# Users of a shared PSUM bank moved inside TensorE's slot of an attention kernel, the other engines' order with them

### What does this kernel compute?

```python
def reference(x, W_Q, W_K, W_V, W_O, b_Q, b_K, b_V, b_O, Wq, routers, leaf_keys, leaf_values, Wout_w, Wout_b):
    xn = layernorm(x)                                   # per token, eps 1e-5
    Q = einsum('hmd,bsm->bshd', W_Q, xn) + b_Q          # K and V likewise
    QK = where(causal, -inf, einsum('bqhd,bkhd->bhqk', Q, K))
    soft = softmax(QK / sqrt(64))
    attn = einsum('em,bqe->bqm', W_O, heads_joined(einsum('bhqk,bkhd->bqhd', soft, V))) + b_O
    gate = sigmoid((xn @ Wq.T) @ routers.T)             # 255 inner nodes
    leaf_prob = product over the 8 levels of g or 1 - g # 256 leaves
    ffn = (leaf_prob @ leaf_values) @ Wout_w.T + Wout_b
    return x + attn + ffn
```

### What was edited?

On TensorE the second transpose of probabilities, the transpose of the leaves, the logits and values in `ps_x` change places, and the projection of pair 2q+3 moves from the middle to the end of the slot (in slots n = 2 it stays ahead of the transpose of x, which moves ahead of the output projection). VectorE and ScalarE take their work in an order to match: on VectorE the split of the transposed x moves from slot n = 3 into slot n = 2, and on ScalarE keeping the projection of pair 2q+3 stays ahead of the second half of the exponentials of pair 2q+1, now behind the second `keep_transposed`. No instruction is added or taken away, and the loops keep their lengths.

```diff
--- before.py
+++ after.py
@@ -39,7 +39,7 @@
     QUADS = PAIRS // 2
     VH = E // QUADS
     SLOTS = BATCH * QUADS
-    FIRST, FIRST_ROW = -1, 2
+    FIRST, FIRST_ROW, ROWS = -1, 2, 2
     T_LAG, V_LAG, O_LAG = 2, 3, 4
     LAST = SLOTS + O_LAG
     PBUF, TBUF, LBUF = 8, 4, 4
@@ -500,26 +500,29 @@
                     scores(2 * q + 1, turn)
                 if is_quad(q - V_LAG):
                     attend(q - V_LAG, 1, turn)
-                if n == 0 and is_row(b - 2):
-                    transpose_out(b - 2, turn)
                 if is_quad(q + 1):
                     project(2 * q + 2, turn)
                 if is_quad(q - T_LAG):
                     transpose_probabilities(2 * (q - T_LAG), turn)
-                    transpose_probabilities(2 * (q - T_LAG) + 1, turn)
+                if n == 0 and is_row(b - 1):
+                    transpose_leaves(b - 1, turn)
+                if n == 0 and is_row(b - 2):
+                    transpose_out(b - 2, turn)
                 if q == 0:
                     make_lw()
                     values(0, 0, None)
-                if n == 0 and is_row(b - 1):
-                    transpose_leaves(b - 1, turn)
                 if n == 1 and is_row(b):
                     gate_logits(b, turn)
                 if n == 2 and is_row(b):
                     values(b, 3, turn)
                 if n == 3 and 0 < b + 1 < BATCH:
                     values(b + 1, 0, turn)
-                if is_quad(q + 1):
+                if is_quad(q - T_LAG):
+                    transpose_probabilities(2 * (q - T_LAG) + 1, turn)
+                if n == 2 and is_quad(q + 1):
                     project(2 * q + 3, turn)
+                if n == 2 and is_row(b + 1):
+                    transpose_x(b + 1, turn)
                 if n == 3 and is_row(b - 1):
                     leaves_out(b - 1, turn)
                 if is_quad(q - O_LAG):
@@ -528,8 +531,8 @@
                     values(b, 1, turn)
                 if n == 1 and is_row(b):
                     values(b, 2, turn)
-                if n == 2 and is_row(b + 1):
-                    transpose_x(b + 1, turn)
+                if n != 2 and is_quad(q + 1):
+                    project(2 * q + 3, turn)
 
             pe.wait_ge(ident_made, 1)
             transpose_weights(0)
@@ -652,45 +655,47 @@
 
             def slot(q, turn):
                 b, n = q // QUADS, q % QUADS
-                if n == 3 and 0 < b + 1 < BATCH:
-                    split_xt(b + 1, turn)
                 if is_quad(q):
                     mask_scores(2 * q, turn)
-                if is_quad(q - 1):
-                    invert_totals(2 * q - 1, turn)
-                if is_quad(q):
                     mask_scores(2 * q + 1, turn)
                 if is_quad(q - V_LAG):
                     split_attended(q - V_LAG, 1, turn)
+                if is_quad(q - 1):
+                    invert_totals(2 * q - 1, turn)
+                if is_quad(q - V_LAG):
+                    round_attended(q - V_LAG, turn)
+                if is_quad(q - T_LAG):
+                    keep_transposed(2 * (q - T_LAG), turn)
                 if n == 0 and is_row(b - 2):
                     finish(b - 2, turn)
-                if is_quad(q - T_LAG):
-                    keep_transposed(2 * (q - T_LAG), turn)
-                    keep_transposed(2 * (q - T_LAG) + 1, turn)
+                if n == 0 and is_row(b - 1):
+                    split_leaves(b - 1, turn)
                 if q == 0:
                     split_weights(wv_hi[:], wv_lo[:], wv_f[:], wv_rounded, wv_split)
+                if is_quad(q - V_LAG):
+                    split_attended(q - V_LAG, 0, turn)
+                if q == 0:
                     keep_values(0, 0, None)
-                if n == 0 and is_row(b - 1):
-                    split_leaves(b - 1, turn)
                 if n == 2 and is_row(b):
                     keep_values(b, 3, turn)
                 if n == 3 and 0 < b + 1 < BATCH:
                     keep_values(b + 1, 0, turn)
-                if is_quad(q - V_LAG):
-                    round_attended(q - V_LAG, turn)
-                    split_attended(q - V_LAG, 0, turn)
+                if is_quad(q - T_LAG):
+                    keep_transposed(2 * (q - T_LAG) + 1, turn)
                 if is_quad(q):
                     invert_totals(2 * q, turn)
+                if n == 2 and is_row(b + 1):
+                    split_xt(b + 1, turn)
+                if n < 2 and is_row(b):
+                    keep_values(b, n + 1, turn)
                 if n == 0 and is_row(b + 1) and is_row(b):
                     row_stats(b + 1, turn)
                 if n == 1 and is_row(b + 1):
                     normalize(b + 1, turn)
-                if n < 2 and is_row(b):
-                    keep_values(b, n + 1, turn)
+                if q == 0:
+                    split_out_weights()
                 if q == 1:
                     split_leaf_weights()
-                if q == 0:
-                    split_out_weights()
 
             V.memset(rt[:, NODES:LEAVES], 0.0)
             V.memset(ones[:], 1.0).then_inc(const_set, 1)
@@ -704,7 +709,7 @@
             split_projection_weights(3)
             split_weights(rw_hi[:], rw_lo[:], ps_w[:, 0:LEAVES], rw_rounded, rw_split)
             dve.wait_ge(mask_made, 1)
-            run(dve, slot, 2)
+            run(dve, slot, ROWS)
 
         @block.scalar
         def _(act):
@@ -789,23 +794,26 @@
                     round_attended(q - V_LAG, turn)
                 if is_quad(q):
                     exponentials(2 * q, 1, turn)
+                if n == 0 and is_row(b - 1):
+                    round_leaves(b - 1, turn)
                 if is_quad(q + 1):
                     keep_projected(2 * q + 2, turn)
                 if is_quad(q - T_LAG):
                     keep_transposed(2 * (q - T_LAG), turn)
-                    keep_transposed(2 * (q - T_LAG) + 1, turn)
-                if n == 0 and is_row(b - 1):
-                    round_leaves(b - 1, turn)
                 if n == 1 and is_row(b):
                     gates(b, turn)
                 if is_quad(q):
                     exponentials(2 * q + 1, 0, turn)
-                if is_quad(q + 1):
+                if is_quad(q - T_LAG):
+                    keep_transposed(2 * (q - T_LAG) + 1, turn)
+                if n == 2 and is_quad(q + 1):
+                    keep_projected(2 * q + 3, turn)
+                if n == 3 and is_row(b - 1):
+                    keep_sum(b - 1, turn)
+                if n != 2 and is_quad(q + 1):
                     keep_projected(2 * q + 3, turn)
                 if is_quad(q):
                     exponentials(2 * q + 1, 1, turn)
-                if n == 3 and is_row(b - 1):
-                    keep_sum(b - 1, turn)
                 if q == FIRST:
                     round_value_weights()
                 if q == 0:
@@ -819,7 +827,7 @@
             round_rw()
             act.wait_ge(bias_scaled, 1)
             act.wait_ge(loaded_biases, 2 * 16)
-            run(act, slot, 2)
+            run(act, slot, ROWS)
 
         @block.gpsimd
         def _(pool):
@@ -916,7 +924,7 @@
 
             reciprocal_deviation(0, None)
             make_mask()
-            run(pool, slot, 2)
+            run(pool, slot, ROWS)
 
 
 # ---- launch: one core; the host only lays data out ----
```

### Where does the old version spend its time?

The page is one execution under the profiler, slowest core; times in us unless marked ns, Lnnn a source line. Parts: engine busy times, 40 slices in busy tenths (PEclk is TensorE's granted clock), DMA queues, the critical chain, the costliest instruction groups (busy, mean ns, idle before and its releaser), DMA issues.

```text
span 1062.0 us, 43539 instructions
## 1 busy us (share of the span) xinstructions
PE 987.2 (93%) x14486; PEld 893.2 (84%) x14486; DVE 796.3 (75%) x3405; ACT 844.0 (79%) x3049; POOL 624.9 (59%) x909
## 2 busy tenths in 40 slices
PE   5899999999999999999999999999999999999997
PEld 4788888888888888889889888888888888898896
DVE  4778777777777777777777777777777877777874
ACT  4878877887787787878778787887887878788883
POOL 2666556566655665655656566655556656566653
PEclk9999999999999999999999999999999999999999
DMA  4000000000000000000000000000000000000000
GB/s 129 7 8 13 11 11 5 6 10 10 11 9 7 5 10 11 11 6 10 6 11 10 11 5 6 11 10 11 5 11 5 10 11 11 6 6 9 6 7 11
DMA packets 23504, 12.46 MB, mean 12 GB/s; under 512 B 4592, under 2 KB 22768, under 8 KB 23408
## 3 DMA queue, kind: packets, MB, share of 16 engines
q1 hardware_dynamic: 23408, 11.55, 4.5%
HBM read 7.35 MB, written 4.19 MB: 11 GB/s over the span
## 4 chain that ended last, share of the span: by engine, by line
PE 57%; DVE 16%; issue 15%; ACT 10%; DVEq 1%; DMA 0%; SPq 0%; ACTq 0%
PE ps_s L346 12%; PE ps_x L396 7%; PE ps_s L333 7%; PE ps_t L287 5%; PE ps_o L396 5%; DVE v_sb L627 4%; ACT p_sb L748 4%; PE ps_w L418 4%; PE ps_t L289 3%; PE ps_t L288 3%; PE ps_x L289 3%; PE ps_x L287 3%; DVE at_hi L633 3%; PE ps_x L288 3%; ACT pt_sb L740 2%
## 5 line engine op out<-in xcount | busy, mean ns | idle before, releaser
L855 POOL TENSOR_TENSOR p_sb<-p_sb,inv 128x256 f32<-128x256 f32 (+1 forms) x512 | 413.1, 828 | 400.9 <-DVE inv L578 398.9
L748 ACT ACTIVATE p_sb<-p_sb,low 128x128 f32<-128x128 f32 (+1 forms) x1024 | 456.4, 452 | 142.5 <-DVE low L587 142.4
L587 DVE CUSTOM_DVE_ANT_0 p_sb<-ps_s,mask 128x128 f32<-128x128 f32 (+1 forms) x1024 | 303.7, 353 | 125.1 <-PE ps_s L333 112.6
L396 PE MATMUL ps_x<-pt_sb,v_sb 64*64 64x64 f32 (+2 forms) x2560 | 189.7, 273 | 46.7 <-DVE v_sb L627 26.9
L396 PEld LDWEIGHTS ps_x<-pt_sb,v_sb 64*64 64x64 f32 x2560 | 146.6, 133 | 81.4 <-issue 79.0
L748 ACT ACTIVATION_READ_ACCUMULATOR p_sb<-p_sb,low 128x1 f32 x1024 | 200.6, 196 | 0.0
L346 PE MATMUL ps_s<-ident,p_sb 128*128 128x128 f32 x1536 | 196.5, 274 | 2.4 <-DVE low L587 2.3
L333 PE MATMUL ps_s<-qk 64*64 64x192 f32 (+3 forms) x4096 | 197.0, 304 | 0.3 <-ACT qk L760 0.3
L396 PE MATMUL ps_o<-pt_sb,v_sb 64*64 64x64 f32 (+2 forms) x2560 | 192.5, 274 | 0.8 <-PE ps_o L396 0.8
L346 PEld LDWEIGHTS ps_s<-ident,p_sb 128*128 128x128 f32 x1536 | 169.7, 140 | 12.0 <-issue 5.5
L287 PE MATMUL ps_t<-xt_hi,wqk_hi 128*128 128x256 f32 x512 | 160.4, 313 | 7.0 <-ACT qk L760 7.0
(11 more groups left out here) (89 smaller groups left out, 1752.3 us busy)
## 6 DMA issues: line engine op xcount, KB each, us to landing
xin<-in_x SPq DMA_DIRECT2D x64, 64.0 KB, 2.3
out<-res SPq DMA_DIRECT2D x64, 64.0 KB, 2.1
wqt<-in_wq_t SPq DMA_DIRECT2D x2, 256.0 KB, 3.1
wkt<-in_wk_t SPq DMA_DIRECT2D x2, 256.0 KB, 4.2
wv_f<-in_wv SPq DMA_DIRECT2D x1, 512.0 KB, 6.0
bv_b<-in_bv SPq DMA_DIRECT2D x1, 512.0 KB, 7.3
wo_f<-in_wo SPq DMA_DIRECT2D x1, 512.0 KB, 3.8
lvt<-in_leaf_values_t SPq DMA_DIRECT2D x1, 128.0 KB, 2.7
```

The source lines that it names most:

```text
L396: last = nc.tensor.matmul(ps_at[j][h * DH:(h + 1) * DH, lo:hi], v_sb[keys, k, col:col + DH], pt_sb[(2 * q + j) % TBUF][keys, h, k * P + lo ...
L587: last = V.tensor_tensor_reduce(p_sb[p % PBUF][:, h, lo:hi], ps_s[p % 2][h][:, lo:hi], mask[:, lo:hi], 1.0, MASKED, ALU.add, ALU.min, low[ ...
L748: last = A.activation(p_sb[p % PBUF][:, h, lo:hi], p_sb[p % PBUF][:, h, lo:hi], ACT.Exp, bias=low[p % LBUF][:, h, t:t + 1], scale=-1.0, ac ...
L855: last = G.tensor_tensor(s[:, :, lo:hi], s[:, :, lo:hi], r[:, :, t:t + 1].to_broadcast([P, 2, hi - lo]), ALU.mult)
```

### How long did it take before?

| what | value |
|---|---|
| median of 3 runs | 1066.04 us (1065.49 to 1067.27) |
| profiled execution, its own time | 1063.81 us |
| span of its profile | 1062.0 us |
| TensorE busy | 987.2 us (93%) |
| VectorE busy | 796.3 us (75%) |
| ScalarE busy | 844.0 us (79%) |
| GpSimd busy | 624.9 us (59%) |
| granted TensorE clock | 0.998 of full |

### What happened to the run time?

Run time went down by 5.6%.

The kernel after took 1005.46 us (median of 4 runs, 1003.96 to 1006.19) against 1065.76 us of the kernel before in the same comparison: a ratio of 0.9437, 95% interval 0.9411 to 0.9463. The profiled execution has a span of 1004.4 us, the granted TensorE clock is 0.995 of full (0.998 before), so the clock has no part in it.

The account below looks back on a forecast made before the run. TensorE, busy 93% of the span, was taken as the bound. Sum: 1066 - 50 (waits gained) + 25 (turns) + 4 (new waits) = 1045 us, range 1021 to 1067 us.

Parts of the forecast that it names:

- I take a like pause for ScalarE: Where the two-row loop turns, ScalarE was taken to pause like VectorE's 2.97 us, its first exponentials starting near 4.6 us, not 3.3 us.
- 25 us of loss over the turns: Late exponentials delay the transposed leaves where the two-row loop turns: about 1.8 us lost per turn, 25 us in 14 turns.
- as forecast (1.8 us): ScalarE, waiting for the closing projection, ends its stream about 1.8 us into TensorE's next slot, where it ended 0.7 us in.
- the rest of the sum: The forecast's terms besides the turns: 1066 us before, 50 us gained in TensorE's waits, 4 us lost to new waits.
- the case that ScalarE turns without a pause: At the loop's turn ScalarE goes on without a pause; the time would be about 1020 us, no separate chance given.
- The gain in the slots: On TensorE, nearly all of 46.7 us of waits at the first product into the shared bank, some 3 us more: 50 us.
- 4 us of new waits: In slots without a turn, logits and values come sooner behind the split; small new waits may cost 4 us.
- cover for VectorE's 0.69 us with the values: At the slot's end, about 0.7 us of projection on TensorE runs while VectorE takes 0.69 us for the values.
- The strongest way to the other side: ScalarE's longer pause and lasting lateness cost 4 us per turn, 0.1 us in 96 other slots: 1082 us; no separate chance.

### Why was the prediction wrong?

The forecast was 1045 us, 21 us under the kernel before, in a range of 1021 to 1067 us; measured were 1005.5 us.

**The main cause of the gain.** TensorE no longer stands at slot starts for engines that empty banks: its idle time before the first attended product of a slot fell from 46.7 to 1.7 us, and its slots of a row from 31.53 to 30.18 us, about 41 us over the kernel. Another 19 us come at the 13 turns of VectorE's two-row loop. Neither comes from one edit. The whole change is 60 us faster, TensorE's order alone is 39 us slower (1104.0 us), the other two engines' orders alone 36 us slower (1100.9 us), the closing projection alone 4 us slower; and with only the closing projection taken out (1070.6 us) or only VectorE's order put back (1070.5 us) the whole gain and 5 us more is lost. Each engine empties the bank in time only if it reaches that work when TensorE's order has it ready. What ScalarE's order is worth by itself was not measured.

**The step that failed: "I take a like pause for ScalarE".** The forecast saw that VectorE stands for 3 us at the turn of its loop, took the same for ScalarE, which the change makes end its stream later, and booked 25 us of loss over the turns. In the kernel after, ScalarE ends its stream 1.9 us into TensorE's slot, as forecast (1.8 us), and its next exponentials start at 1.9 to 2.2 us, not at 4.6 us. They start 0.76 us after VectorE's first mask, at every turn of the kernel before and of the kernel after: ScalarE waits there for VectorE and shows no pause of its own. The rows on record before the forecast had this already, VectorE's mask at 531.66 us and ScalarE's exponentials, with VectorE named as what they waited for, at 532.42 us.

Nor was it seen that VectorE's pause was already being paid for: a slot 0 behind a turn took 9.17 us against 7.58 us, 1.59 us more at each of 13 turns. With VectorE's loop alone made four rows long the kernel before took 1056.35 us, 8.8 us less, which shows that this time belongs to VectorE's turn; where ScalarE and GpSimd turned without it, the two slots behind took 0.3 us more. The change moves the end of VectorE's stream from 0.4 to 1.4 us ahead of TensorE's slot. The pause then passes for the most part while TensorE makes the scores that VectorE has to wait for anyway: its first mask starts 1.1 to 1.4 us into the slot, against 1.1 us without a turn, and the turned slot costs 0.10 us more than another. With VectorE's order put back, its stream ended 0.3 us ahead and the turned slot cost 1.63 us more again. A gain of 19 us in place of a loss of 25 us is 44 us, and 1045 - 44 = 1001 us is what the rest of the sum would have given.

The forecast did name the case that ScalarE turns without a pause, at 1020 us, just outside its own range of 1021 to 1067 us. That case came, and the time was still 15 us lower, because it held no gain at VectorE's turns.

**The gain in the slots**, forecast at 50 us less 4 us of new waits, was measured at 41 us. The mechanism was right, the term a little too large. Its reading from idle time alone was loose on both sides: the first attended products of slots 1 to 3 started 1.49, 0.94 and 1.33 us into the slot and now start at 0.6 us; that is 1.96 us per row, or 63 us over 32 rows, and more than the 46.7 us of recorded idle time, probably since a product counts as busy for its modelled length; but what follows takes 0.1 to 0.2 us more per slot, so that 1.35 us per row remain. The Trainium skill says in "Perfetto Trace Analysis", section "Identifying the Most-Contended Engine", that TensorE's matmul busy share is not a good measure of how near a kernel is to its limit, and that the arithmetic done per time and the busy share of the weight loads serve better. Here both shares rose, matmuls from 93% to 98% and weight loads from 84% to 91% of the span; no run here tests which of them tells better what is left.

**What made the closing projection pay.** The forecast told it as cover for VectorE's 0.69 us with the values. That much holds (in slots 1 and 2 the closing projection alone won 0.47 and 0.34 us), but it had overlooked that the projection covered something where it stood: the rounding and the split of the leaves. Moved away alone, it left TensorE waiting 0.90 us for them, and slot 0 grew by 0.97 us. In the whole change, where TensorE transposes the leaves one block earlier and ScalarE and VectorE take them earlier in their streams, slot 0 is at 7.72 us; with VectorE's order put back alone it is at 8.47 us.

**The strongest way to the other side**, that ScalarE's lateness lasts through the row, did not come: its exponentials wait for VectorE less than before (30.8 us in all against 142.4 us), for ScalarE now waits for the projections instead (57.9 us in all against 2.8 us). Nor did it last: without a turn slots 1 to 3 are 0.15 to 0.73 us shorter than before, and slot 0 is 0.14 us longer.

**What stays open** is why ScalarE's turn costs so much less than VectorE's. Work still queued when the last wait of a stream ends seems to hide part of a turn: with VectorE's and ScalarE's orders alone, VectorE had 1.24 us of work from the start of its last instruction that had to wait, in place of 0.51 us before, and stood for 2.4 us in place of 3.0 us. From the start of that instruction to the first mask behind the turn it took 3.7 us there and 3.5 us before. ScalarE in the kernel after needs no more than 1.7 us counted in the same way (from 0.19 to 1.88 us into the slot), all of it filled with work. So queued work by itself does not explain the difference; no run here shows what does.

### What carries over to other kernels?

Where engines share a bank in a fixed order, an order is one choice over all of them: a test of one engine's part alone can come out nearly 4% slower although the whole is 6% faster. Before moving a block of work away from a place, ask which chain it covered there, not only which one it will cover. For loops, compare the slot behind a turn with the same slot elsewhere: the difference is the price of the turn, and it can be hidden by letting the engine that pauses end its stream earlier than the engine that sets the pace. Before giving an engine a pause of its own, read what released it: an idle stretch that ends a fixed time after another engine's instruction is that engine's pause, seen twice.

### What did the runs show of the hardware?

Where VectorE's loop turns, 2.3 to 3.3 us (once 3.5 us) lie between two of its instructions in all eight kernels, also with a loop of four rows (3.0 to 3.5 us). Where its stream ends early this is little more than the wait for scores, 2.54 us in the kernel after without a turn against 2.6 to 2.9 us with one. None of the other engines shows such a pause. ScalarE starts 0.76 us after VectorE's first mask at every turn of every kernel. GpSimd goes on without idle time at its turns in the kernel after. TensorE, whose loop turns at every row, starts its scores at the turn 0.21 us after the start of its last product, as between its other slots.

The Trainium skill, "Runtime: NRT & Kernel Launch", section "Instruction fetch mechanics", says that a taken branch to a target outside the instruction memory's window of two pages has to fetch it first. VectorE's pause fits that rule; that ScalarE shows nothing like it is not explained by it, and no run here separates the two.
